# The last chunk's output projection of a selective-scan layer, made in the scan's block instead of one of its own

## The chip, the cores and the metric

The kernel runs on the 8 cores of one Trainium2 chip, without any exchange between them. Each of the four batch rows has two cores: an even core computes the first 2688 positions, an odd core the other 1408, for which it first needs the scan's state at its start. The metric is the device time of the slowest core, in microseconds.

## What is computed

The layer has a selective scan and a small feed-forward part, both on the normalised input. Cut to what the change touches:

```python
x = silu(causal_depthwise_conv(rmsnorm(resid) @ in_w.T))
delta = softplus(x @ wd1.T @ wd2.T + wd2_b)
Bm, Cm = x @ wb.T, x @ wc.T
# per channel e and state n, over time:
h = exp(dt * A) * h + (dt * xt) * bt
y = sum_n h * ct
y = (y + x * W_D) * silu(skip)
return resid + y @ out_w.T          # the output projection
```

There are 2048 channels, which are 16 tiles of 128 (`ET` = 16), 16 states (`NS`), and 1024 output columns (`D`). The sum of everything but `y @ out_w.T` lies in DRAM as `racc` when the scan starts.

## The kernel before

A core's program runs in stages, each a block in which every engine has its own list of instructions and waits on semaphores: feed-forward, input projection, on odd cores the state at their start (`prefix_state`), then `scan_own`, then `project_out`.

`scan_own` cuts the core's positions into chunks of 7 tiles of 128 positions: three chunks of 7 on even cores (`NO` = 21), and one of 7 and one of 4 on odd cores (`NO` = 11). Within a chunk it goes through the 16 channel tiles. A chunk's channel tile is a unit `w`, of `U` in all, and has 16 steps `k`, one for each state: TensorE makes dt * x * B by 64-column products into `s_psu` (`make_u`, L1618), ScalarE makes exp(dt * A) (L1801), VectorE scans over time (L1839), GpSimd multiplies by C (`hcb`, L1880), and TensorE adds the product to the unit's y in `s_psy` (`sum_y`, L1628), four steps behind. VectorE's `gate` (L1812) multiplies y by the silu of the skip branch into `s_ymb`, of which there are two in turn, and SyncE stores it to `sym` in DRAM (`store_y`, L1509). The order on each engine is that of the code; there is no planner.

The output projection takes a tile of 128 positions with all 16 channel tiles, thus 16 accumulating matmuls for each half of 512 columns. For all chunks but the last this is done inside `scan_own`, while the next chunk is scanned: `pieces` gives each unit one half tile, for which SyncE loads `s_ymt` from `sym` and `s_rp` from `racc` (L1552, L1556), TensorE makes the 16 matmuls into `s_pso` (L1669), VectorE adds the `racc` rows (L1817), and SyncE stores them (L1516).

For the last chunk it is `project_out`, a block of its own. SyncE loads a position tile's 16 channel tiles (L1901) and its `racc` rows (L1903) into three buffers in turn; TensorE makes 32 matmuls per position tile into one of three two-bank tiles (L1924); VectorE adds 1024 columns (L1932); SyncE stores 512 KB (L1907, L1911). An odd core has 4 such tiles, an even core 7. `oww`, the output weights, is in SBUF since early in the scan.

Names that the change uses: `xrc` holds the input of the skip matmuls (L1656), `Bd` and `Crep` the B and C operands of the chunk; all three are loaded once per chunk. `s_kp` counts finished skip halves, `s_u` finished `make_u`, `s_hc` GpSimd's products, `s_ym` gates, `s_st` stores of `s_ymb`.

Of the kernel before, what the change touches and what calls it, by code (L numbers as in the profile page):

```python
# [12 lines left out]
ET = E // 128  # L13
# [27 lines left out]
def build_nc():  # L41
# [1340 lines left out]
    def scan_own(NO, first, oww, late):  # L1382
# [96 lines left out]
        piece_at = {w: q for q, (w, tt, cs) in enumerate(pieces)}  # L1479

        with nc.Block(no_gpsimd_drain=True) as blk:
            @blk.sync
            def _(sp):
# [34 lines left out]

                load_x(sp, 0)
# [12 lines left out]
                for w in range(U):  # L1532
                    if w >= 1:
                        store_y(sp, w - 1)
# [31 lines left out]
                store_y(sp, U - 1)  # L1566
# [4 lines left out]
            def _(pe):  # L1571
# [100 lines left out]

                first_delta(pe)
# [3 lines left out]
                for k in range(U * NS + 4):  # L1677
                    w, n = k // NS, k % NS
                    if k < U * NS:
                        if w + 1 < U and n in (1, 4):  # L1680
                            low_delta(pe, w + 1, n // 4)
                        if w + 1 < U and n in (12, 14):
                            turned(pe, w + 1, n // 14)
                        if n == 5 and w > 0:
                            open_y(pe, w)
                        if n in (6, 7, 9, 10):
                            skip(pe, w, n // 9, 4 * (n % 3 == 1))
                        if w in piece_at and n in (11, 13, 15):
                            output(pe, piece_at[w], *{11: (0, 5), 13: (5, 11), 15: (11, ET)}[n])
                        make_u(pe, w, n)  # L1690

                    upto = k - 4
                    if w > 0 and n == 4 and k < U * NS:
                        upto -= 1
                    while summed <= upto:
                        sum_y(pe, summed)
                        summed += 1

# [107 lines left out]
            def _(v):  # L1806
# [36 lines left out]
                gate(v, U - 1)  # L1843

# [37 lines left out]
        return chunks[-1][0] // 128  # L1882


    def project_out(T0, NO, oww):
        ymt = [sb(f"c4_ymt{j}", [128, ET, 128], BF16) for j in range(3)]
        rtile = [sb(f"c4_r{j}", [128, D]) for j in range(3)]
        ps_o = [ps(f"c4_pso{j}", [128, D]) for j in range(3)]
        o_ld = [Sem(nc, f"q_ld{j}") for j in range(3)]
        o_pe = Sem(nc, "o_pe_last")  # L1890
        o_sum = Sem(nc, "o_dve_last")
        o_st = [Sem(nc, f"q_st{j}") for j in range(3)]

        with nc.Block(no_gpsimd_drain=True) as blk:
            @blk.sync
            def _(sp):
                for i, tt in enumerate(range(T0, NO)):
                    if i >= 3:
                        sp.wait_ge(o_pe.sem, i - 2)
                        sp.wait_ge(o_st[i % 3].sem, o_st[i % 3].n)  # L1900
                    sp.dma_start(out=ymt[i % 3][:].rearrange("p a k -> p (a k)"),  # L1901
                                 in_=sym[tt].rearrange("p a k -> p (a k)")).then_inc(o_ld[i % 3].up(16), 16)
                    sp.dma_start(out=rtile[i % 3][:], in_=racc[tt * 128:(tt + 1) * 128, :]).then_inc(  # L1903
                        o_ld[i % 3].up(16), 16)
                    if i >= 2:
                        sp.wait_ge(o_sum.sem, i - 1)
                        sp.dma_start(out=out[(tt - 2) * 128:(tt - 1) * 128, :], in_=rtile[(i - 2) % 3][:]).then_inc(  # L1907
                            o_st[(i - 2) % 3].up(16), 16)
                for i in (NO - T0 - 2, NO - T0 - 1):
                    sp.wait_ge(o_sum.sem, i + 1)  # L1910
                    sp.dma_start(out=out[(T0 + i) * 128:(T0 + i + 1) * 128, :], in_=rtile[i % 3][:]).then_inc(  # L1911
                        o_st[i % 3].up(16), 16)
                for s in o_st:
                    sp.wait_ge(s.sem, s.n)

            @blk.tensor
            def _(pe):
                for i in range(NO - T0):
                    pe.wait_ge(o_ld[i % 3].sem, 32 * (i // 3 + 1))
                    if i >= 3:  # L1920
                        pe.wait_ge(o_sum.sem, i - 2)
                    for et in range(ET):
                        for ds in range(2):
                            mi = pe.matmul(ps_o[i % 3][:, ds * CH:(ds + 1) * CH], ymt[i % 3][:, et, :],  # L1924
                                           oww[:, et, ds * CH:(ds + 1) * CH], start=(et == 0), stop=(et == ET - 1))
                    mi.then_inc(o_pe.up())

            @blk.vector
            def _(v):
                for i in range(NO - T0):  # L1930
                    v.wait_ge(o_ld[i % 3].sem, 32 * (i // 3 + 1))
                    v.tensor_tensor(rtile[i % 3][:], ps_o[i % 3][:], rtile[i % 3][:], ALU.add)._wait_ge(  # L1932
                        o_pe.sem, i + 1).then_inc(o_sum.up())

    def program(NO, NPRE):
# [11 lines left out]
        last = scan_own(NO, NPRE * 128, oww, None if NPRE else late)  # L1947
        free_to(1)
        project_out(last, NO, oww)
# [60 lines left out]
```

## Time and profile before

| | us |
|---|---|
| median of 3 runs | 2843.66 |
| lowest, highest | 2841.51, 2848.74 |
| the profiled execution | 2838.83 |
| its span (slowest core, 1) | 2837.3 |
| spans of the odd cores (1, 3, 5, 7) | 2837.3, 2834.1, 2837.3, 2834.1 |
| spans of the even cores (0, 2, 4, 6) | 2809.2, 2805.9, 2812.1, 2809.7 |

In core 1's span VectorE is busy for 87%, ScalarE and GpSimd for 78% each, TensorE for 69%. The span is the time from a core's first to its last instruction; the execution's time also holds what lies around it. Starts in a timeline count from the start of the core's own span. A row's busy time for matmuls is a model, since they are pipelined: a single one shows 0.38 us where a series of them advances faster than that.

### The profile page before, as it was taken

What the parts mean: (1) busy time and instruction counts of PE and PEld (TensorE: products, weight loads), DVE (VectorE), ACT (ScalarE), POOL (GpSimd) and SP (SyncE); (2) the same over time, 40 slices, a digit from 0 to 9 for tenths busy, and PEclk for the clock granted to TensorE, in tenths of its full rate; (3) what the DMA queues carried; (4) which work ended last, traced back from release to release, by engine and by line L of the source; (5) the groups of instructions that cost most, each with busy time, mean ns of one, the idle gap of its engine ahead of it and who ended that gap; (6) DMA issues with size and microseconds to landing.
All of it is one profiled execution on the core that took longest, in us unless ns stands there. A gap on an engine that the chain in (4) does not pass through costs nothing. (4 is left out here: it accounts for less than half of the span.)

```text
span 2837.3 us, 62766 instructions; the slowest of 8 cores (2805.9 to 2837.3 us)
## 1 busy us (share of the span) xinstructions
PE 1945.2 (69%) x22775; PEld 1247.6 (44%) x22775; DVE 2460.4 (87%) x2444; ACT 2226.0 (78%) x2813; POOL 2221.6 (78%) x1812
## 2 busy tenths in 40 slices
PE   1255788897998656666666666656766776677776
PEld 0133344443444345555555555533433443344443
DVE  6886789966888669999999999969999999899984
ACT  5987677653555579999999999958888888788882
POOL 5776678874467548988888887739999999888983
PEclk9997899999999858777777777768889989788988
DMA  6665659897343481111001101072111101622222
GB/s 208 223 204 190 226 206 303 286 266 253 140 148 139 155 188 37 27 42 31 22 31 31 30 22 31 12 157 87 28 28 40 30 28 37 107 83 74 74 70 97
DMA packets 177841, 311.40 MB, mean 110 GB/s; under 512 B 34981, under 2 KB 98938, under 8 KB 177530
## 3 DMA queue, kind: packets, MB, share of 16 engines
q1 hardware_dynamic: 177530, 307.28, 35.1%
q8 instruction: 192, 3.15, 0.5%
q14 instruction: 119, 0.97, 0.1%
HBM read 216.66 MB, written 90.58 MB: 108 GB/s over the span
## 5 line engine op out<-in xcount | busy, mean ns | idle before, releaser
L1839 DVE TENSOR_TENSOR_SCAN s_hb<-s_ab,h_sb,s_psu 128x896 f32<-128x896 f32 (+1 forms) x512 | 821.5, 1662 | 71.1 <-PE s_psu L1618 53.0
L1880 POOL TENSOR_TENSOR s_hcb<-s_hb,s_Crep 128x896 bf16<-128x896 f32 (+1 forms) x512 | 765.5, 1524 | 83.9 <-DMA s_Crep<-sC 47.2
L1370 DVE SCALAR_TENSOR_TENSOR pf_E<-pf_E,pf_psu 128x1344 f32<-128x1344 f32 x482 | 723.6, 1550 | 46.7 <-PE pf_psu L1202 42.2
L1273 ACT ACTIVATE pf_E<-pf_D,A_sb 128x1344 f32<-128x1344 f32 x482 | 650.2, 1414 | 1.3 <-DVE pf_E L1370 1.1
L1202 PE MATMUL pf_psu<-pf_Bd,pf_dxT 128*128 128x64 bf16 x10080 | 473.7, 213 | 256.7 <-DVE pf_E L1370 254.2
L1202 PEld LDWEIGHTS pf_psu<-pf_Bd,pf_dxT 128*128 128x128 bf16 x10080 | 426.0, 111 | 315.3 <-issue 314.6
L1801 ACT ACTIVATE s_ab<-s_dt,A_sb 128x896 f32<-128x896 f32 (+1 forms) x512 | 439.3, 871 | 35.3 <-DVE s_hb L1839 33.8
L1618 PE MATMUL s_psu<-s_Bd,s_dxT 128*128 128x64 bf16 x5632 | 279.7, 203 | 166.1 <-DVE s_hb L1839 149.5
L1618 PEld LDWEIGHTS s_psu<-s_Bd,s_dxT 128*128 128x128 bf16 x5632 | 239.6, 105 | 307.7 <-issue 287.4
L1628 PE MATMUL s_psy<-s_hcb,eye_sb 128*128 128x512 bf16 (+1 forms) x768 | 266.2, 413 | 50.4 <-POOL s_hcb L1880 47.8
L494 DVE SCALAR_TENSOR_TENSOR w_x<-w_big,w_x 128x1024 f32<-128x1024 f32 (+1 forms) x224 | 259.3, 1157 | 38.2 <-ACT w_big L731 33.6
L896 PE MATMUL c_psx<-wall 128*128 128x512 bf16 (+3 forms) x1280 | 243.1, 345 | 12.5 <-PEq L308 12.5
L450 POOL TENSOR_TENSOR w_x<-w_x,w_sml 128x1024 f32<-128x1024 f32 (+1 forms) x112 | 208.2, 1859 | 45.1 <-DVE w_sml L524 37.9
L443 POOL TENSOR_TENSOR w_q<-w_x,w_sml 128x1024 bf16<-128x1024 f32 (+1 forms) x112 | 208.1, 1858 | 44.3 <-DVE w_x L494 43.9
L1312 POOL TENSOR_SCALAR pf_dt<-pf_dt 128x704 f32<-128x704 f32 (+1 forms) x62 | 116.9, 1885 | 77.0 <-ACT pf_dt L1225 75.7
L896 PEld LDWEIGHTS c_psx<-wall 128*128 128x128 bf16 x1280 | 122.4, 100 | 119.5 <-issue 24.4
L596 PE MATMUL w_pst<-eye_sb,w_q 128*128 128x128 bf16 x858 | 78.6, 244 | 137.8 <-ACT wall L679 71.5
L731 ACT ACTIVATE w_big<-w_x 128x1024 f32<-128x1024 f32 (+1 forms) x112 | 110.9, 990 | 63.8 <-DVE w_x L494 42.9
L1022 POOL CAST c_xcbf<-c_xc 128x896 bf16<-128x896 f32 (+2 forms) x80 | 69.2, 865 | 100.4 <-ACT c_xc L937 99.9
L559 PE MATMUL f_psg<-wall,f_xq 128*128 128x448 bf16 (+1 forms) x528 | 126.5, 386 | 30.7 <-ACT f_h L686 30.3
L1317 POOL TENSOR_TENSOR pf_hl<-pf_dt,pf_xct 128x1344 bf16<-128x1344 f32 x31 | 94.6, 3052 | 61.9 <-ACT pf_dt L1235 61.9
L518 DVE TENSOR_REDUCE w_sml<-w_x 128x64 f32<-128x1024 f32 (+1 forms) x112 | 130.7, 1167 | 12.7 <-DMA w_x<-wg 10.5
(161 smaller groups left out, 3755.2 us busy)
## 6 DMA issues: line engine op xcount, KB each, us to landing
w_xl<-x_pre SPq DMA_DIRECT2D x42, 512.0 KB, 4.4
sxc<-c_xc SPq DMA_DIRECT2D x48, 448.0 KB, 2.6
pf_xct<-sxc SPq DMA_DIRECT2D x32, 672.0 KB, 4.5
racc<-f_r SPq DMA_DIRECT2D x33, 512.0 KB, 5.9
w_x<-wg SPq DMA_DIRECT2D x22, 512.0 KB, 6.3
w_xl<-x_own SPq DMA_DIRECT2D x22, 512.0 KB, 4.5
w_x<-wu SPq DMA_DIRECT2D x22, 512.0 KB, 6.3
f_r<-racc SPq DMA_DIRECT2D x22, 512.0 KB, 7.8
```

The costliest lines, as they stand in the source:

```text
L443: pool.tensor_tensor(wq[c % 3][:, :width(c)].rearrange("p (m k) -> p m k", k=16), x3(c), spread(c, 0), ALU.mult)._wait_ge(w_rd.sem, 2 * (c ...
L450: pool.tensor_tensor(x3(c), x3(c), spread(c, 1), ALU.mult)._wait_ge(w_rc.sem, c + 1).then_inc(w_dv.up())
L494: return v.scalar_tensor_tensor(x, b, BIG + 4.0, x, ALU.max, op)
L896: mi = pe.matmul(ps_x[n % 3][:, g0 * 128:g1 * 128], inw[:, et, kd, :], xrT[:, place + g0:place + g1, kd, :], start=(kd == 0), stop=(kd == 7))
L1202: mi = pe.matmul(ps_u[k % 2][:, b * 64:(b + 1) * 64], dxT[:, tb, :], B5[:, n5, tb % 2, tb // 2, :], start=True, stop=True)
L1273: act.activation(out=Eb[k % NE][:], in_=Db[:, cols(w)], func=AF.Exp, scale=A_sb[:, col:col + 1])._wait_ge(b_cs.sem, w + 1).then_inc(b_E.up())
L1370: v.scalar_tensor_tensor(Eb[k % NE][:], Eb[k % NE][:], 1.0, ps_u[k % 2][:, 0:CW], ALU.mult, ALU.mult, accum_out=acc[:, col, c:c + 1])._wai ...
L1618: mi = pe.matmul(ps_u[k % 2][:, tb * 64:(tb + 1) * 64], dxT[w % 2][:, tb, :], Bd[:, n, tb % 2, tb // 2, :], start=True, stop=True)
L1628: mi = pe.matmul(ps_y[:, c0:c0 + cw], eye_sb[:], hcb[k % 4][:, c0:c0 + cw], start=False, stop=(n == NS - 1))
L1801: act.activation(out=ab[k % 4][:, 0:width(w)], in_=dtile[w % 2][:, 0:width(w)], func=AF.Exp, scale=A_sb[:, col:col + 1])._wait_ge(s_ex.sem ...
L1839: v.tensor_tensor_scan(hb[k % 4][:, 0:width(w)], ab[k % 4][:, 0:width(w)], ps_u[k % 2][:, 0:width(w)], h0_sb[:, col:col + 1], ALU.mult, AL ...
L1880: pool.tensor_tensor(hcb[k % 4][:, 0:wd], hb[k % 4][:, 0:wd], Crep[:, n, 0:wd], ALU.mult)._wait_ge(s_h.sem, k + 1).then_inc(s_hc.up())
```

## The change

`project_out` is gone, and `scan_own` makes the last chunk's projection at the end of its own block.

- SyncE no longer stores the last two units' `s_ymb`. In the last unit, once all skip matmuls have run, it loads the first 14 channel tiles of up to four position tiles into the space of `xrc`, then the `racc` rows of all position tiles into the space of `Crep`, each as soon as GpSimd is through with that part, and on even cores then three more position tiles into the space of `Bd`.
- TensorE takes channel tiles 14 and 15 straight from the two `s_ymb` buffers. A step `g` is a half tile of 512 columns with 16 matmuls; the steps use eight banks in turn: `s_psz`, `s_pso`, the four halves of the two `s_psu`, and the two of `s_psy`. Steps 0 and 1 are made, without their last matmul, between the last four `sum_y`; steps 2 and 3 without their last matmul behind them; then TensorE waits for the last gate, makes the four last matmuls, and goes on with step 4.
- VectorE adds 512 columns per step after the last gate, and SyncE stores 256 KB per step.

```diff
+        NP, NL, T0, KEPT = len(pieces), chunks[-1][1] // 128, chunks[-1][0] // 128, ET - 2
+        xr_flat, bd_flat, c_flat = [xrc[:].rearrange("p t a b -> p (t a b)"),
+                                    Bd[:].rearrange("p n h j k -> p (n h j k)"),
+                                    Crep[:].rearrange("p n t -> p (n t)")]
+        ys = [(xr_flat if i < 4 else bd_flat)[:, i % 4 * KEPT * 128:(i % 4 + 1) * KEPT * 128].rearrange(
+            "p (a k) -> p a k", k=128) for i in range(NL)]
+        rs = [c_flat[:, i * 2 * D:(i + 1) * 2 * D].bitcast(F32) for i in range(NL)]
...
+        last_bank = [ps_z[:], ps_o[:]] + [t[:, h * CH:(h + 1) * CH] for t in (ps_u[0], ps_u[1], ps_y) for h in range(2)]
+        steps = [(i, h) for i in range(NL) for h in range(2)]
...
+                def last_loads(sp):
+                    sp.wait_ge(s_kp.sem, 2 * U)
+                    for j in range(2):
+                        sp.wait_ge(s_st[j].sem, s_st[j].n)
+                    for i in range(min(4, NL)):
+                        sp.dma_start(out=ys[i], in_=sym[T0 + i][:, 0:KEPT, :]).then_inc(y_ld[i][0].up(16), 16)
+                    for i in range(NL):
+                        sp.wait_ge(s_hc.sem, NS * (U - 1) + min(NS, -(-(i + 1) * 2 * D // C2)))
+                        sp.dma_start(out=rs[i], in_=racc[(T0 + i) * 128:(T0 + i + 1) * 128, :]).then_inc(
+                            r_ld[i][0].up(16), 16)
+                    for i in range(4, NL):
+                        sp.wait_ge(s_u.sem, NS * U)
+                        sp.dma_start(out=ys[i], in_=sym[T0 + i][:, 0:KEPT, :]).then_inc(y_ld[i][0].up(16), 16)
+
+                def last_stores(sp):
+                    for g, (i, h) in enumerate(steps):
+                        sp.wait_ge(o_sum.sem, NP + g + 1)
+                        sp.dma_start(out=out[(T0 + i) * 128:(T0 + i + 1) * 128, h * CH:(h + 1) * CH],
+                                     in_=rs[i][:, h * CH:(h + 1) * CH]).then_inc(o_st[g % 2].up(16), 16)
...
-                    if w >= 1:
+                    if 1 <= w < U - 1:
                         store_y(sp, w - 1)
...
-                store_y(sp, U - 1)
+                last_loads(sp)
+                last_stores(sp)
...
+                def last_output(pe, g, e0, e1):
+                    i, h = steps[g]
+                    if e0 == 0:
+                        pe.wait_ge(y_ld[i][0].sem, y_ld[i][1])
+                        if g == 0:
+                            pe.wait_ge(s_Te.sem, 2 * U)
+                            pe.wait_ge(s_ow.sem, 16)
+                            pe.wait_ge(s_ym.sem, U - 1)
+                        if g == 1:
+                            pe.wait_ge(s_sk.sem, 3 * U - 1)
+                        if g >= 8:
+                            pe.wait_ge(o_sum.sem, NP + g - 7)
+                    for et in range(e0, e1):
+                        x = ys[i][:, et, :] if et < KEPT else ymb[et % 2][:, i * 128:(i + 1) * 128]
+                        mi = pe.matmul(last_bank[g % 8], x, oww[:, et, h * CH:(h + 1) * CH],
+                                       start=(et == 0), stop=(et == ET - 1))
                     if e1 == ET:
                         mi.then_inc(o_pe.up())
...
+                    else:
+                        last_output(pe, n // 2, 8 * (n % 2), (8, ET - 1)[n % 2])
...
+                for g in (2, 3):
+                    last_output(pe, g, 0, ET - 1)
+                pe.wait_ge(s_ym.sem, U)
+                for g in range(4):
+                    last_output(pe, g, ET - 1, ET)
+                for g in range(4, len(steps)):
+                    last_output(pe, g, 0, ET)
...
                 gate(v, U - 1)
+                for g, (i, h) in enumerate(steps):
+                    if h == 0:
+                        v.wait_ge(r_ld[i][0].sem, r_ld[i][1])
+                    r = rs[i][:, h * CH:(h + 1) * CH]
+                    v.tensor_tensor(r, last_bank[g % 8], r, ALU.add)._wait_ge(o_pe.sem, NP + g + 1).then_inc(o_sum.up())
...
-        last = scan_own(NO, NPRE * 128, oww, None if NPRE else late)
-        free_to(1)
-        project_out(last, NO, oww)
+        scan_own(NO, NPRE * 128, oww, None if NPRE else late)
```

The new `else` belongs to `if k < U * NS` in TensorE's loop: the loop's four turns behind the last `make_u`, in which before only `sum_y` stood. Line numbers of the changed code are higher: the sum's 1628 is 1662, `make_u`'s 1618 is 1652, and the new projection's matmul is 1721.

What stands on TensorE on an odd core, from the last product of the last unit on, before (`s_hcb0` to `s_hcb3` are the four buffers of GpSimd's products, `c4_ymt` the loaded tiles):

```order
L1618 MATMUL s_psu1_227<-s_Bd_197,s_dxT1_208 128x64 x8
L1628 MATMUL s_psy_228<-s_hcb3_217,eye_sb 128x512
L1628 MATMUL s_psy_228<-s_hcb0_214,eye_sb 128x512
L1628 MATMUL s_psy_228<-s_hcb1_215,eye_sb 128x512
L1628 MATMUL s_psy_228<-s_hcb2_216,eye_sb 128x512
L1628 MATMUL s_psy_228<-s_hcb3_217,eye_sb 128x512
L1481 UNCONDITIONAL_BRANCH
L1916 UNCONDITIONAL_BRANCH
L1924 MATMUL c4_pso0_237<-c4_oww_196,c4_ymt0_231 128x512 x32
L1924 MATMUL c4_pso1_238<-c4_oww_196,c4_ymt1_232 128x512 x32
L1924 MATMUL c4_pso2_239<-c4_oww_196,c4_ymt2_233 128x512 x32
L1924 MATMUL c4_pso0_237<-c4_oww_196,c4_ymt0_231 128x512 x32
```

and now, from the sum behind the last product to the last sum:

```order
L1662 MATMUL s_psy_219<-s_hcb3_208,eye_sb 128x512
L1721 MATMUL s_psz_220<-c4_oww_187,s_xrc_211 128x512 x8
L1662 MATMUL s_psy_219<-s_hcb0_205,eye_sb 128x512
L1721 MATMUL s_psz_220<-c4_oww_187,s_xrc_211 128x512 x6
L1721 MATMUL s_psz_220<-c4_oww_187,s_ymb0_209 128x512
L1662 MATMUL s_psy_219<-s_hcb1_206,eye_sb 128x512
L1721 MATMUL s_pso_221<-c4_oww_187,s_xrc_211 128x512 x8
L1662 MATMUL s_psy_219<-s_hcb2_207,eye_sb 128x512
L1721 MATMUL s_pso_221<-c4_oww_187,s_xrc_211 128x512 x6
L1721 MATMUL s_pso_221<-c4_oww_187,s_ymb0_209 128x512
L1662 MATMUL s_psy_219<-s_hcb3_208,eye_sb 128x512
L1721 MATMUL s_psu0_217<-c4_oww_187,s_xrc_211 128x512 x14
```

The half tiles 0 and 1, without the matmul for channel tile 15, moved ahead of the last four sums. Behind them stands now:

```order
L1721 MATMUL s_psu0_217<-c4_oww_187,s_ymb0_209 128x512
L1721 MATMUL s_psu0_217<-c4_oww_187,s_xrc_211 128x512 x14
L1721 MATMUL s_psu0_217<-c4_oww_187,s_ymb0_209 128x512
L1721 MATMUL s_psz_220<-c4_oww_187,s_ymb1_210 128x512
L1721 MATMUL s_pso_221<-c4_oww_187,s_ymb1_210 128x512
L1721 MATMUL s_psu0_217<-c4_oww_187,s_ymb1_210 128x512 x2
L1721 MATMUL s_psu1_218<-c4_oww_187,s_xrc_211 128x512 x14
L1721 MATMUL s_psu1_218<-c4_oww_187,s_ymb0_209 128x512
L1721 MATMUL s_psu1_218<-c4_oww_187,s_ymb1_210 128x512
```

Two more half tiles come ahead of the four matmuls that read `s_ymb1`, the last gate's result. On SyncE, the end of an odd core's list before:

```order
L1556 DMA s_rp1_225<-racc 128x512
L1509 DMA sym<-s_ymb0_218 128x4x128
L1516 DMA out<-s_rp1_225 128x512
L1509 DMA sym<-s_ymb1_219 128x4x128
L1481 UNCONDITIONAL_BRANCH
L1895 UNCONDITIONAL_BRANCH
L1901 DMA c4_ymt0_231<-sym 128x2048
L1903 DMA c4_r0_234<-racc 128x1024
L1901 DMA c4_ymt1_232<-sym 128x2048
L1903 DMA c4_r1_235<-racc 128x1024
L1901 DMA c4_ymt2_233<-sym 128x2048
L1903 DMA c4_r2_236<-racc 128x1024
```

and now:

```order
L1529 DMA out<-s_rp0_215 128x512
L1585 DMA s_ymt_214<-sym 128x2048
L1589 DMA s_rp1_216<-racc 128x512
L1529 DMA out<-s_rp1_216 128x512
L1537 DMA s_xrc_211<-sym 128x1792 x4
L1540 DMA s_Crep_189<-racc 128x1024 x4
L1549 DMA out<-s_Crep_189 128x512 x8
L1494 UNCONDITIONAL_BRANCH
```

The two stores to `sym` left the list, and eight loads, `s_xrc<-sym` and `s_Crep<-racc`, take the place of those behind the block's change, with no store of `out` between them.

## Rows read from the trace of the kernel before

**Rows 1.** Cores view: span and mean granted TensorE clock of each core.
```profile
core 1: 2837.3 us, clock 0.850
core 2: 2805.9 us, clock 0.908
...
core 4: 2812.1 us, clock 0.915
```

**Rows 2.** Chain that ended last, core 1: start us, duration us, what.
```profile
2803.01 29.84 PE c_pso L1924 x128
```

**Rows 3.** Timeline of core 1: start us, duration us, engine, line, operation, count.
```profile
2788.74 0.38 PE L1628 MATMUL s_psy<-s_hcb,eye_sb 128*128 128x512 bf16 x1
...
2790.10 3.49 POOL L1880 TENSOR_TENSOR s_hcb<-s_hb,s_Crep 128x512 bf16<-128x512 f32 x3 [0.50 <-DVE s_hb L1839]
...
2790.57 1.47 PE L1628 MATMUL s_psy<-s_hcb,eye_sb 128*128 128x512 bf16 x3
...
2793.74 0.59 PE L1628 MATMUL s_psy<-s_hcb,eye_sb 128*128 128x512 bf16 x1 [0.58 <-POOL s_hcb L1880]
2794.36 0.69 DVE L1812 TENSOR_TENSOR s_ymb<-s_psy,s_skt 128x512 bf16<-128x512 f32 x1 [2.00 <-PE s_psy L1628]
...
2797.63 0.32 SPq L1901 DMA_DIRECT2D c_ymt<-sym  x1
...
2803.01 29.83 PE L1924 MATMUL c_pso<-c_oww,c_ymt 128*128 128x512 bf16 x128 [8.69 <-DMA c_r<-racc]
...
2825.98 1.23 DVE L1932 TENSOR_TENSOR c_r<-c_pso,c_r 128x1024 f32<-128x1024 f32 x1 [5.68 <-PE c_pso L1924]
...
2832.88 1.23 DVE L1932 TENSOR_TENSOR c_r<-c_pso,c_r 128x1024 f32<-128x1024 f32 x1 [5.68 <-PE c_pso L1924]
2834.18 0.33 SPq L1911 DMA_DIRECT2D out<-c_r  x1
```

**Rows 4.** Windows view of core 1: PE, PEld, DVE, ACT, POOL busy us; clock; DMA share, GB/s.
```profile
2790.00:2795.00 5.00, 3.04 (x13) 0.87 (x13) 3.00 (x4) 0.00 (x0) 3.46 (x3) 0.51 0.02 5
2803.00:2807.30 4.30, 4.29 (x11) 1.56 (x12) 0.00 (x0) 0.00 (x0) 0.00 (x0) 0.51 0.95 386
2807.30:2833.00 25.70, 25.55 (x119) 11.34 (x117) 3.79 (x4) 0.00 (x0) 0.00 (x0) 1.00 0.28 103
```

**Rows 5.** Timeline of core 1, TensorE alone, two units earlier.
```profile
2704.89 0.58 PE L1618 MATMUL s_psu<-s_Bd,s_dxT 128*128 128x64 bf16 x8 [0.56 <-DVE s_hb L1839]
...
2711.69 0.40 PE L1618 MATMUL s_psu<-s_Bd,s_dxT 128*128 128x64 bf16 x8
```

**Rows 6.** Timeline of core 1: the last skip matmuls, and seven scans in a row.
```profile
2459.29 8.52 DVE L1839 TENSOR_TENSOR_SCAN s_hb<-s_ab,h_sb,s_psu 128x512 f32<-128x512 f32 x7 [0.71 <-PE s_psu L1618]
...
2780.05 8.31 DVE L1839 TENSOR_TENSOR_SCAN s_hb<-s_ab,h_sb,s_psu 128x512 f32<-128x512 f32 x7 [0.70 <-PE s_psu L1618]
...
2783.10 0.60 PE L1656 MATMUL s_pso<-s_xrc,s_skw 128*128 128x256 bf16 x4
```

**Rows 7.** DMA issues of core 1 by stretch and by tile: count, KB, us to landing.
```profile
c_ymt<-sym SPq DMA_DIRECT2D x3, 512.0 KB, 5.7
...
sym<-s_ymb SPq DMA_DIRECT2D x1, 128.0 KB, 2.0
...
DMA to landing us min/median/max: 3.5/4.8/7.3
...
out<-c_r SPq DMA_DIRECT2D x1, 512.0 KB, 2.6
...
out<-s_rp SPq DMA_DIRECT2D x1, 256.0 KB, 3.4
...
L1552 SPq DMA_DIRECT2D s_ymt<-sym x14: 320/381/391, 2457.2 to 2754.2; - x14
```

**Rows 8.** Lines view of core 1, VectorE, 2690 to 2838, forms kept apart.
```profile
L1817 DVE TENSOR_TENSOR s_rp<-s_pso,s_rp 128x512 f32<-128x512 f32 x4 | 2.7, 666 | 0.0
```

**Rows 9.** Windows view, 700 to 715, of core 1; columns as above.
```profile
700.00:715.00 15.00, 14.82 (x78) 7.34 (x77) 14.57 (x13) 9.39 (x14) 7.23 (x27) 1.00 0.35 138
```

More of the change, by code:

```diff
@@ L1479, in scan_own @@
         piece_at = {w: q for q, (w, tt, cs) in enumerate(pieces)}
+        NP, NL, T0, KEPT = len(pieces), chunks[-1][1] // 128, chunks[-1][0] // 128, ET - 2
[5 more added lines that the diff above has]
+        rs = [c_flat[:, i * 2 * D:(i + 1) * 2 * D].bitcast(F32) for i in range(NL)]
+        y_ld = [(s_C[i], 16 * NCK + 16) if i < 4 else (s_ld[i - 4], 16 * len(range(i - 4, U, 3)) + 16)
+                for i in range(NL)]
+        r_ld = [(s_bd[i], 64 * (NCK + (first > 0) * (1 + i // 3)) + 16) if i < 4 else (s_xr, 16 * NCK + 16) if i == 6
+                else (o_r[i - 4], 16 * len(pieces[i - 4::2]) + 16) for i in range(NL)]
+        last_bank = [ps_z[:], ps_o[:]] + [t[:, h * CH:(h + 1) * CH] for t in (ps_u[0], ps_u[1], ps_y) for h in range(2)]
+        steps = [(i, h) for i in range(NL) for h in range(2)]
         with nc.Block(no_gpsimd_drain=True) as blk:
@@ L1671, in output @@
                         mi.then_inc(o_pe.up())
+                def last_output(pe, g, e0, e1):
[14 more added lines that the diff above has]
+                                       start=(et == 0), stop=(et == ET - 1))
+                    if e1 == ET:
+                        mi.then_inc(o_pe.up())
                 first_delta(pe)
@@ L1881, in _ @@
                         s_h.sem, k + 1).then_inc(s_hc.up())
[L1882 to L1933, printed above, removed]
```

## Prediction, made before the changed kernel ran

> **What bounds the kernel now.** I read the cores first. The odd cores end last, core 1 at 2837.3 us, the even ones at 2805.9 to 2812.1 [rows 1]. So only the odd cores' end counts as long as the even cores stay under it. The chain that ended last on core 1 is short: a load, 29.84 us of output projection on TensorE [rows 2], and one add. The timeline ahead of it shows what the page cannot [rows 3]: the last sums over the states start at 2790.57 and, waiting for GpSimd in between, run to 2794.33, VectorE's gate ends at 2795.05, its result is stored, the loads of the next block leave from 2797.63 on, and the first matmul of the projection starts at 2803.01. Between 2794.3 and 2803.0 TensorE does nothing, and between 2791 and 2794.3 little. Then come 128 matmuls, which nothing interrupts: VectorE's adds stand 6.905 us apart, which is 32 matmuls of 0.2158 us [rows 3]. The end is bound by TensorE with an empty start.
>
> The profiled execution took 2838.83 us with a span of 2837.3. It was shorter than the median of the runs shown, 2843.66. I make the sum against the profiled one and take the difference from the median.
>
> **TensorE's start, gain.** In the changed code the first of the three sums at 2790.57, for the fifth state from the end, still stands right behind the last product; it starts at the same time and at the lower clock takes 0.43. So the first moved matmul can start at 2791.0 instead of 2803.01: 12.0 us earlier. It needs the first load, of which below, and two banks whose readers (the copy of the turned product, the copy of the skip) ran microseconds before.
>
> **TensorE's work, same.** The 128 matmuls of 512 columns remain 128. Now four sums stand among them, so 132 x 0.2158 = 28.5 us are to be done from 2791.0 on, against 27.6 before. That costs 0.9. GpSimd's last three products end at 2791.3, 2792.4 and 2793.6 (three in 3.49 from 2790.10 [rows 3]), and no sum is reached before its product: 8, 7, 8 and 7 matmuls stand ahead of them, and even at the higher clock these are 1.7 us each. The price of that is that the last sum comes late, as the 34th matmul, at about 2801.1 with the clock's loss below; the gate (0.69) then ends at 2801.8. Who waits for it are the four closing matmuls behind another 30, reached at 2807.6. So the cover is 5.8 us, and the gate, which before led the chain, costs nothing.
>
> **The clock, a loss.** The granted clock of a core's tail is at the lower of its two levels, 1.2 GHz, from 2790 to 2795 (mean 0.51) [rows 4]. It fell there while TensorE waited for the scan: 0.38 for a 512-column matmul at 2788.74, 0.59 at 2793.74 [rows 3]. In an earlier unit it did the same with TensorE partly busy: eight products took 0.58 at 2704.89, and again 0.40 at 2711.69 [rows 5], so it lay low for about 6.8 us. In the tail it fell at about 2789.7, so I let it rise at 2796.5: 5.5 us of the moved work run at half rate, which loses 2.75 us. Bounds: it rises 4.3 us after TensorE becomes busy, as it did after 2803.01 [rows 4], a loss of 2.1; or the low state lasts until 2799, a loss of 4. I take 2.75, since that row has the same engine state ahead of it. The loss in the trace was 29.83 - 27.62 = 2.2. TensorE then ends at 2791.0 + 28.5 + 2.75 = 2822.2, against 2832.86.
>
> **Loads.** Removed are the two last stores of the gated rows (the second one, about 2795.1 to 2797.6, was on the chain) and the change of blocks. Added ahead of the tail: SyncE waits until the unit's last skip matmuls have run (they end at 2783.70 [rows 6]) and then issues four loads of 448 KB and four of 512 KB, at 0.4 to 0.5 each. The older stores, for which it waits too, left at least a unit earlier. The first load leaves at 2783.8. Six loads of 512 KB that left together landed in a median of 5.7 us, the loads of that tile in 3.5 to 7.3 [rows 7]. So it lands between 2787.3 and 2791.1, most likely at 2788.5, ahead of 2791.0. Nothing that another engine needs is queued behind SyncE's waits there: the last half tile's store is issued ahead of them. The second tile's load is first needed at about 2801, the racc rows at 2807.8. Their other cost could be a slower scan. VectorE's scans lead the last unit; seven of them took 8.52 us from 2459.29 on, beside a load of 512 KB issued at 2457.2, and 8.31 from 2780.05 on without one [rows 6, 7]. So I take 0 and keep 1 us as the bound.
>
> **The end.** Behind the last matmul stood an add of 1024 columns (1.225) and a store of 512 KB (issued 2834.18, 2.6 to landing, 0.5 to the span's end). Now there are an add of 512 columns (0.666, the same form as line 1817's) and a store of 256 KB [rows 3, 7, 8]. No row shows such a store alone; 128 KB landed in 2.0, 512 KB in 2.6, and 256 KB beside other transfers in 3.4. I take 2.2, since the last store is alone, with the bounds 2.0 and 3.4. 4.44 becomes 0.02 + 0.67 + 0.06 + 2.2 + 0.5 = 3.45: a gain of 1.0 (bounds -0.2 and 1.2). The four earlier adds, 2.7 us together, are done by 2810.5, ahead of the fifth group at about 2811.9.
> The Trainium skill ("DMA: Bandwidth & Descriptors", section "Anatomy of one DMA") fits a transfer issued by GpSimd as about 2.0 us plus its bytes at 436 GB/s; an estimate by that is 2.6 us for 256 KB and 3.2 for 512 KB, where the trace has 2.6 for the latter. By it the store's difference would be 0.6, not 0.4, and the sum 0.2 us better.
>
> **Sum.** 12.0 - 0.9 - (2.75 - 2.2) + 1.0 = 11.6 us. The span becomes 2825.7, the execution 2827.2, and against the median 2843.66 - 11.6 = 2832.1; I say 2832. The even cores have the same change with 224 matmuls and more to gain; even unchanged, their longest, 2812.1, stays 13 us below. With the bounds of the terms the gain is 9 to 13.5.
>
> **Rivals.** (a) The loads share the DMA engines and land together. For it: they leave within 4 us, 3.93 MB in all, and the DMA moved 386 GB/s at 0.95 busy in such a burst [rows 4]. That is 10.2 us, so the first tile would be there at about 2796, 5 us late; TensorE would wait with the sums behind it. The gain would be 6.6 and the time 2837. Against it: the first projection matmul started 5.4 us after the first of six loads was issued, long before their 3 MB were through. 10 in 100.
> (b) Slower than before: the clock stays at 1.2 GHz. At half rate each matmul costs another 0.2158. If all 132 ran so, 28.5 us would be lost and not 2.75, and the time would be 2843.7 + 14.1 = 2858. It decides when more than 13 + 11.6 / 0.2158 = 67 of the 132 run low. For it: from 2803.0 to 2807.3 it was at 0.51 with TensorE busy throughout, so being busy does not lift it at once. Against it: from 2807.3 on, in the same 128 matmuls, it was 1.00 without a break [rows 4]. 4 in 100.
> (c) The four cores of a die slow each other when their dense stretches meet. At the granted mean of 0.85 that core 1 has over its span [rows 1], a matmul would take 0.254 instead of 0.2158, and the 132 of them 5.0 us more: a gain of 6.6, 2837. For it: the even cores end with the same kind of stretch, at most 31 us ahead of the odd ones [rows 1], and both stretches move. Against it: in 700 to 715 the cores had TensorE busy for 14.8 to 15.0 of 15 us at a granted clock of 1.00, core 1 and the seven others alike [rows 9]; and the even cores move by more than the odd ones do, so the stretches stay apart. 3 in 100.
> The mechanism of (c) is also a rule of the Trainium skill ("TensorE: Matmul & The Clock Gate", section "Seeing it yourself"), by which a die goes to 13/16 of the clock once three of its cores run dense matmuls. An estimate by its 13/16 is 0.2656 per matmul, 6.6 us more, 2838.7. The stretch in rows 9 does not agree with it.
> (d) The change doesn't start early: TensorE gets to the moved matmuls only behind the last sum, at 2794.3. The sums are then behind it, so it ends 1.9 us later than forecast (2794.3 + 27.6 + 2.2): a gain of 9.7, 2834. Against it: the order has 30 of the moved matmuls ahead of that sum. 4 in 100.
>
> **How the numbers follow.** A measurement of this kernel can tell about 0.3%, 8.5 us, from no change. Forecast 76 in 100, of which 5 fall short of 8.5 us; (a) 10, (b) 4, (c) 3, (d) 4, nothing named 3 (2 within, 1 slower). Faster 71 + 4 = 75; within 0.3% 5 + 10 + 3 + 2 = 20; slower 5. The range reaches from a gain of 13.5 and 3 us of spread in the medians, 2826.5, over (a), (c) and (d) to 2839.5.
>
> **What would show it.** On core 1: the first projection matmul at about 2791.0, ahead of the last sums; the gate's end at about 2802; no idle TensorE up to 2822; the clock low until about 2796.5; adds 3.45 us apart; a span of 2825.7, odd cores still last. Wrong if TensorE waits for a load at its first moved matmul, if the clock falls again, or if the scans of the last unit are longer than 1.3 us.

## The result, and the profile after

| | before | changed |
|---|---|---|
| median of 7 runs, us | 2842.14 | 2829.91 |
| ratio, 95% interval | | 0.9952, 0.9939 to 0.9965 |
| profiled execution / its span | 2838.83 / 2837.3 | 2829.91 / 2828.3 |
| odd cores' spans (1, 3, 5, 7) | 2837.3, 2834.1, 2837.3, 2834.1 | 2821.0, 2828.3, 2818.6, 2816.7 |
| longest even core | 2812.1 | 2801.4 |

The kernel is 13.6 us faster by the ratio, 12.2 by the medians; 11.6 were forecast. In some executions of any of these kernels a die (cores 0 to 3 or 4 to 7) runs at a lower granted clock and ends later; the ratios leave such executions out, and where a profile caught one, the text names the cores that it is read from.

The spans by core, which answer to [rows 1]:

```profile
core 1: 2821.0 us, clock 0.851
core 2: 2801.4 us, clock 0.911
core 3: 2828.3 us, clock 0.844
core 4: 2794.5 us, clock 0.913
core 5: 2818.6 us, clock 0.853
...
core 7: 2816.7 us, clock 0.855
```

The odd cores still end last, but now they differ by 11.6 us where they differed by 3.2. To separate the tail from what comes ahead, I count it from the first matmul of the scan's last product (2790.17 on core 1 before) to the end of the core's span. It was 47.13, 46.43, 47.82 and 46.86 us on the four odd cores, mean 47.1, and is now 34.37, 34.22, 35.00 and 34.43, mean 34.5: 12.6 us less. (The first expectations below count from the product's last matmul and so say 46.8 and 34.2.) The timeline of core 3, now the slowest, answers to [rows 3]; the changed code's `make_u` is L1652, the sum L1662, the projection L1721, the gate L1874, the add L1910, the loads L1537 and L1540, the stores L1549:

```profile
2787.79 1.74 SPq L1537 DMA_DIRECT2D s_xrc<-sym  x4
...
2789.62 2.52 SPq L1540 DMA_DIRECT2D s_Crep<-racc  x4
...
2794.01 3.49 POOL L1947 TENSOR_TENSOR s_hcb<-s_hb,s_Crep 128x512 bf16<-128x512 f32 x3 [0.51 <-DVE s_hb L1901]
...
2794.08 0.59 PE L1652 MATMUL s_psu<-s_Bd,s_dxT 128*128 128x64 bf16 x8 [0.66 <-DVE s_hb L1901]
...
2794.48 0.61 PE L1662 MATMUL s_psy<-s_hcb,eye_sb 128*128 128x512 bf16 x1
...
2794.89 3.48 PE L1721 MATMUL s_psz<-c_oww,s_xrc 128*128 128x512 bf16 x8
...
2798.20 0.38 PE L1662 MATMUL s_psy<-s_hcb,eye_sb 128*128 128x512 bf16 x1
...
2803.60 0.38 PE L1662 MATMUL s_psy<-s_hcb,eye_sb 128*128 128x512 bf16 x1
...
2804.01 0.69 DVE L1874 TENSOR_TENSOR s_ymb<-s_psy,s_skt 128x512 bf16<-128x512 f32 x1 [7.74 <-PE s_psy L1662]
...
2810.29 0.38 PE L1721 MATMUL s_psz<-c_oww,s_ymb 128*128 128x512 bf16 x1
...
2811.47 14.79 SPq L1549 DMA_DIRECT2D out<-s_Crep  x8
...
2821.71 0.69 DVE L1910 TENSOR_TENSOR s_Crep<-s_psy,s_Crep 128x512 f32<-128x512 f32 x1 [2.76 <-PE s_psy L1721]
...
2825.17 0.69 DVE L1910 TENSOR_TENSOR s_Crep<-s_psy,s_Crep 128x512 f32<-128x512 f32 x1 [2.76 <-PE s_psy L1721]
```

The first moved matmul starts 0.81 us behind the start of the last product (2794.89 and 2794.08), without a wait in its row; 8, 7, 8 and 7 of them stand between the sums. The gate ends at 2804.70, and the closing matmul that needs it starts at 2810.29. From 2794.89 to the last add at 2825.17 TensorE has no gap. The tail of the chain that ended last, in place of [rows 2]:

```profile
2795.09 3.27 PE s_psz L1721 x8
2803.98 6.47 PE s_psu L1721 x30
...
2818.22 6.92 PE s_psy L1721 x32
```

The windows of core 3 answer to [rows 4], with its columns: the last stretch ahead of full speed, and the rest of TensorE's work. The clock is at the lower level in the whole first window and, read in windows of half a microsecond, up to 2798.1, and at the full one from there on.

```profile
2794.89:2797.50 2.61, 2.61 (x8) 0.96 (x7) 1.39 (x2) 0.00 (x0) 2.58 (x3) 0.50 1.03 419
2797.50:2825.00 27.50, 27.50 (x127) 12.30 (x125) 5.25 (x8) 0.00 (x0) 0.01 (x1) 0.99 0.28 104
```

The last store, alone on the queues, and the eight loads, whose burst [rows 7] could only bound:

```profile
out<-s_Crep SPq DMA_DIRECT2D x1, 256.0 KB, 2.0
...
s_Crep<-racc SPq DMA_DIRECT2D x4, 512.0 KB, 9.4
s_xrc<-sym SPq DMA_DIRECT2D x4, 448.0 KB, 6.0
```

### The profile page after: what moved, and what is told of

Read it like the earlier page. It is cut to its first block and busy times, and to the rows that moved or that the text cites. A ratio compares the mean times of both kernels' runs of the same rounds, so it can differ in the third digit from the quotient of the medians.

```text
span 2828.3 us, 62770 instructions; the slowest of 8 cores (2794.2 to 2828.3 us)
## 1 busy us (share of the span) xinstructions
PE 1961.9 (69%) x22775; PEld 1265.4 (45%) x22775; DVE 2462.0 (87%) x2448; ACT 2230.5 (79%) x2813; POOL 2222.1 (79%) x1812
## 5 line engine op out<-in xcount | busy, mean ns | idle before, releaser
L1901 DVE TENSOR_TENSOR_SCAN s_hb<-s_ab,h_sb,s_psu 128x896 f32<-128x896 f32 (+1 forms) x512 | 821.5, 1662 | 70.2 <-PE s_psu L1652 50.2
L1202 PE MATMUL pf_psu<-pf_Bd,pf_dxT 128*128 128x64 bf16 x10080 | 489.9, 216 | 244.6 <-DVE pf_E L1370 242.2
L1202 PEld LDWEIGHTS pf_psu<-pf_Bd,pf_dxT 128*128 128x128 bf16 x10080 | 441.6, 113 | 304.0 <-issue 303.5
L1652 PE MATMUL s_psu<-s_Bd,s_dxT 128*128 128x64 bf16 x5632 | 278.3, 203 | 166.2 <-DVE s_hb L1901 148.5
L1652 PEld LDWEIGHTS s_psu<-s_Bd,s_dxT 128*128 128x128 bf16 x5632 | 238.0, 104 | 306.3 <-issue 286.8
L1662 PE MATMUL s_psy<-s_hcb,eye_sb 128*128 128x512 bf16 (+1 forms) x768 | 263.3, 408 | 50.0 <-POOL s_hcb L1947 47.9
L494 DVE SCALAR_TENSOR_TENSOR w_x<-w_big,w_x 128x1024 f32<-128x1024 f32 (+1 forms) x224 | 259.2, 1157 | 39.7 <-ACT w_big L731 35.4
L518 DVE TENSOR_REDUCE w_sml<-w_x 128x64 f32<-128x1024 f32 (+1 forms) x112 | 130.7, 1167 | 11.9 <-DMA w_x<-wg 9.7
```

What stands on the lines that cost most here:

```text
L494: return v.scalar_tensor_tensor(x, b, BIG + 4.0, x, ALU.max, op)
L1202: mi = pe.matmul(ps_u[k % 2][:, b * 64:(b + 1) * 64], dxT[:, tb, :], B5[:, n5, tb % 2, tb // 2, :], start=True, stop=True)
L1652: mi = pe.matmul(ps_u[k % 2][:, tb * 64:(tb + 1) * 64], dxT[w % 2][:, tb, :], Bd[:, n, tb % 2, tb // 2, :], start=True, stop=True)
L1662: mi = pe.matmul(ps_y[:, c0:c0 + cw], eye_sb[:], hcb[k % 4][:, c0:c0 + cw], start=False, stop=(n == NS - 1))
L1901: v.tensor_tensor_scan(hb[k % 4][:, 0:width(w)], ab[k % 4][:, 0:width(w)], ps_u[k % 2][:, 0:width(w)], h0_sb[:, col:col + 1], ALU.mult, AL ...
```

## The experiments

The edits are given against the changed kernel, if nothing else is said.

**The changed kernel once more.**

> The changed kernel once more, beside the variants. Measure used in all runs: the tail, from the start of the scan's last product to the end of the span, as the mean of the four odd cores (46.8 us in the kernel before, 34.2 in the changed one; single cores within 0.8 of the mean). Theory A (the gain is the tail's, the rest of the span is untouched and only scatters by some us per core): tail 34.2, time 12 to 14 us below the kernel before, ratio 0.995 to 0.996. Rival B (part of the measured gain came from an earlier stage): the last product starts earlier than in the kernel before in the mean of the odd cores, by more than 1 us again.

The ratio was 0.9950 (0.9931 to 0.9970), the tails 34.40, 34.23, 34.21 and 34.25, mean 34.3. So the mean tail repeats within 0.2 us. Rival B's mark was hit here: the last products start at 2784.6 in the mean of the odd cores, and at 2788.6 in the kernel before. A second profile of the kernel before tells how much such a mean scatters.

**The kernel before, again.**

> The kernel before, unchanged, for a second profile of it. Theory A: the odd cores' tails are 46.4 to 47.8 again; the place at which the tail starts scatters by 5 us or more from core to core and run to run, as in the profiles of all changed kernels (last product between 2778 and 2800), since that comes from the stages ahead. Rival B (the change makes the cores drift apart, or makes an earlier stage shorter): the odd cores' last products lie within 3 us of each other as in the first profile, near 2788.6.

Against the kernel before itself the ratio was 1.0014 (0.9990 to 1.0038). Tails 47.04, 47.10, 47.03 and 47.48, mean 47.2. The last products start at 2783.96, 2787.90, 2791.37 and 2791.42, a spread of 7.5 us. Their mean is 2788.7, as in the first profile (2788.6); in the eight profiles of the changed kernel and of its variants that leave the unit's steps at the same length it lies between 2784.6 and 2791.8, with a mean of 2788.9. So the narrow spread in the first profile (3.2 us of the odd cores' spans) was a chance draw, and rival B's drifting cores fall. Its other half, a stage ahead that got shorter, is not shown, but not excluded either: the changed kernel's own two means are 2786.6 and 2784.6, and only the variants bring the mean of the eight up. In the runs timed beside the repeats, the odd cores' mean span is 2836.8 for the kernel before (13 runs) and 2822.7 for the changed one (9 runs). That is 14.1, or 1.5 us more than the tails give. The runs' own means scatter by 2.7 and 3.4 us, which leaves a standard error of about 1.4 us on the difference. In the seven variants below the same count also exceeds the tails, by 0.2 to 2.0 us, though against the same runs of the kernel before. What the remainder is, and whether it is one, stays open.

**The moved half tiles behind the sums.**

```diff
-                    else:
-                        last_output(pe, n // 2, 8 * (n % 2), (8, ET - 1)[n % 2])
...
-                for g in (2, 3):
+                for g in range(4):
                     last_output(pe, g, 0, ET - 1)
```

> Half tiles 0 to 3 all stand behind the last sum, none among the last four sums. Theory A: TensorE idles between the sums as before and starts the projection 3.4 us later than in the changed kernel, but has the 4 sums behind it (0.9 us at full rate) and the gate ends 6.7 us sooner; the tail is 34.2 + 3.4 - 1.7 (sums that ran at the lower clock there) = 36.1 us, or up to 37 if the clock then rises later. Rival C (the four sums' delay had a price, since the gate comes late): the tail is 34.2 or shorter.

Ratio to the kernel before 0.9955 (0.9940 to 0.9970), tails 36.21, 36.85, 36.26 and 37.41, mean 36.7: 2.2 to 2.4 us more than the changed kernel's. The first moved matmul starts at +4.01 instead of +0.81, 3.2 us later, and has four sums fewer among the rest (0.9). The gate ends at +4.88 and not at +10.8, and that gives nothing: 3.2 less 0.9 is the whole difference. Theory A holds, C falls. In the time of the whole kernel the two cannot be told apart.

**The loads behind the last gate.** The edit above, and

```diff
                     sp.wait_ge(s_kp.sem, 2 * U)
+                    sp.wait_ge(s_ym.sem, U)
```

> As in the run with the half tiles behind the last sum, and the loads leave only when the last gate has ended. What remains of the change is one block instead of two, the last two channel tiles from SBUF, and half tiles in eight banks. Theory A: the store's 2.5 us between gate and loads is gone, the loads still take 3.5 to 5 us to the first matmul, which starts 4.5 us behind the gate's end instead of 8.0; the end is 1.3 us shorter as in the changed kernel. Tail 46.8 - 3.5 - 1.3 = 42.0. Rival H (the change of blocks itself cost the time ahead of the loads): the same start, but the first load would leave at once behind the gate in both; told apart by the time from gate to first load, 2.6 us before.

Tails 41.34, 41.71, 42.78 and 42.61, mean 42.1. The first load leaves 0.2 us behind the gate, and the first matmul follows 3.9 us behind that. So the early start of the loads is worth 42.1 - 36.7 = 5.4 us, and what is left of the change 47.1 - 42.1 = 5.0. The start and the tail are near what theory A said, but between it and rival H this run cannot choose, since the store and the change of blocks are both gone here. To see how much of these 5.0 is the stored result's way and how much the change of blocks, the stores were put back.

**The same, with the stores waited for.**

```diff
-                    if 1 <= w < U - 1:
+                    if w >= 1:
                         store_y(sp, w - 1)
...
+                store_y(sp, U - 1)
                 last_loads(sp)
```

> As the run with late loads, in one block, but the last two units' results are stored to DRAM too, and the loads wait until the stores have landed. Nothing reads them. Theory A (the 2.6 us from the gate's end to the first load in the kernel before is the store's way): first load 2.4 to 2.6 us behind the gate, tail 42.1 + 2.3 = 44.4. Rival H (the change of blocks is part of these 2.6 us): first load 2.0 us or less behind the gate, since a store of 128 KB lands in 2.0.

Read from cores 1 and 3. SyncE's timeline of core 3, whose gate ended at 2790.15:

```profile
2790.23 0.37 SPq L1522 DMA_DIRECT2D sym<-s_ymb  x1
2792.28 1.74 SPq L1538 DMA_DIRECT2D s_xrc<-sym  x4
```

The first load leaves 2.13 us behind the gate, against 2.58 before. So the store is 1.9 of the 2.4 us saved and the change of blocks about 0.45. Both theories had a part right: A's 2.4 was too much, H's small price is there. The tails are 44.65 and 45.33, 3.3 and 3.6 us above the same cores' with late loads. Beside the 1.9 of the store, 1.4 us of it on core 1 are matmuls that ran at the lower clock, and on core 3 0.5 of this kind and 1.2 of the load's way: its first matmul came 5.06 us behind the first load (3.83 with late loads), that of core 1 3.80. No run tells what makes this way longer.

**The last two channel tiles through DRAM.** The last two units' results are stored, and loaded again into `s_ymt`; TensorE waits for them where it waited for the gate.

```diff
+                def load_tile(sp, j):
+                    sp.dma_start(out=ymt[:, 7 * j:7 * j + NL, :], in_=sym[T0:T0 + NL, :, KEPT + j, :].rearrange(
+                        "t p k -> p t k")).then_inc(o_ld.up(16), 16)
...
+                def last_tile(sp):
+                    store_y(sp, U - 1)
+                    sp.wait_ge(s_st[(U - 1) % 2].sem, s_st[(U - 1) % 2].n)
+                    sp.wait_ge(o_ld.sem, 16 * NP + 16)
+                    load_tile(sp, 1)
...
-                        x = ys[i][:, et, :] if et < KEPT else ymb[et % 2][:, i * 128:(i + 1) * 128]
+                        if et >= KEPT and g < 4:
+                            pe.wait_ge(o_ld.sem, 16 * (NP + 1 + et - KEPT))
+                        x = ys[i][:, et, :] if et < KEPT else ymt[:, 7 * (et - KEPT) + i, :]
```

> The changed kernel, but the last two units' results are stored and loaded again as in the kernel before, into the earlier projections' buffer. Theory A: the last one comes back 0.1 + 2.0 + about 4 us after the gate's end, and TensorE needs it 5.6 us after the gate's end, so it waits 0.5 to 2 us: tail 34.7 to 36.2. Rival I (the two tiles from SBUF are what gives most of the gain, as the store and the load stood on the chain before): tail above 38.

Ratio 0.9948 (0.9932 to 0.9964), tails 32.44, 34.35, 35.08 and 34.28, mean 34.0. No wait appeared on the last result, and both theories missed: SyncE issued the store at 2799.09 and the load at 2801.18, the load landed in 2.3, thus at 2803.5, and the first matmul that needs channel tile 15, the first of the four closing ones, starts at 2804.60, without a wait.

SyncE on core 3 of this run, and the load's landing:

```profile
2799.09 0.37 SPq L1522 DMA_DIRECT2D sym<-s_ymb  x1
2801.18 0.37 SPq L1533 DMA_DIRECT2D s_ymt<-sym  x1
...
s_ymt<-sym SPq DMA_DIRECT2D x1, 128.0 KB, 2.3
```

TensorE there; the first row is still half tile 3's matmul for channel tile 14, the two behind it are closing ones:

```profile
2804.38 0.38 PE L1735 MATMUL s_psu<-c_oww,s_ymt 128*128 128x512 bf16 x1
2804.60 0.38 PE L1735 MATMUL s_psz<-c_oww,s_ymt 128*128 128x512 bf16 x1
2804.82 0.38 PE L1735 MATMUL s_pso<-c_oww,s_ymt 128*128 128x512 bf16 x1
```

With the half tiles 2 and 3 as cover, taking the last two channel tiles from SBUF gives nothing here: the load was there 1.1 us before it was needed. (Core 1 has the short tail because its clock did not fall, of which next.)

**The clock.** 16 matmuls without a use keep TensorE busy in the last unit.

```diff
+                        if w == U - 1 and n in (11, 13, 15):
+                            if n == 11:
+                                pe.wait_ge(s_Te.sem, 2 * U)
+                            for et in range(*{11: (0, 5), 13: (5, 11), 15: (11, ET)}[n]):
+                                pe.matmul(ps_z[:], ymt[:, et, :], oww[:, et, 0:CH], start=True, stop=True)
                         make_u(pe, w, n)
```

> The changed kernel with 16 extra matmuls of 512 columns whose result nothing reads (bank of half tile 0, before it is used), 5, 6 and 5 of them in the last unit's steps 11, 13 and 15. Theory F (the clock falls before the tail because TensorE waits for the scan, and this costs 1.8 us of the tail): no matmul of the tail runs at half rate, tail 32.4. Rival G (the clock's low state comes in any case at this place): tail 34.2.

Tails 32.39, 32.45, 32.45 and 32.46: 2.0 us less than the changed kernel, with a spread of 0.07 us where its two profiles have 0.8 and 0.2. Windows of core 1 here, from just ahead of the first moved matmul (2791.68) on:

```profile
2789.00:2794.00 5.00, 5.00 (x44) 2.34 (x41) 3.94 (x4) 1.87 (x3) 4.47 (x5) 1.00 1.03 409
2794.00:2820.00 26.00, 26.00 (x122) 11.72 (x120) 5.25 (x8) 0.00 (x0) 0.54 (x1) 1.00 0.28 107
```

and of core 1 of the changed kernel, whose first moved matmul starts at 2787.44:

```profile
2786.00:2791.00 5.00, 4.37 (x18) 1.93 (x19) 2.83 (x3) 0.40 (x1) 3.52 (x4) 0.51 1.03 413
2791.00:2817.00 26.00, 26.00 (x122) 11.72 (x120) 5.25 (x8) 0.00 (x0) 0.00 (x0) 1.00 0.23 86
```

Theory F holds. The low state of the changed kernel's tail comes from TensorE's waiting in the last unit's steps, where no half tile stands, and costs 2.0 us. Two comparable runs, 2834.0 and 2824.0 us, are too few for a ratio of whole times. The last unit did not get longer: from its residual add to the last product 19.2 to 19.7 us on the four cores, 19.5 to 19.7 in the changed kernel.

**The end in one piece.** The last position tile is added with one instruction of 1024 columns and stored with one DMA of 512 KB.

```diff
...
+                    if i == NL - 1:
+                        if h == 1:
+                            whole = ps_y if g % 8 == 7 else ps_u[1]
+                            v.tensor_tensor(rs[i], whole[:], rs[i], ALU.add)._wait_ge(
+                                o_pe.sem, NP + g + 1).then_inc(o_sum.up())
+                        continue
```

> The changed kernel, but the last position tile is added as 1024 columns and stored as 512 KB, as in the kernel before. Theory A: from TensorE's last matmul to the span's end 4.4 us instead of 3.15, tail 34.2 + 1.2 = 35.4. Rival J (the end got shorter only through the smaller add): tail 34.8, and the store lands after the same time in both.

Ratio 0.9971 (0.9953 to 0.9989). From the start of the last add to the span's end it takes 4.31, 4.32, 4.34 and 4.26 us, against 3.13 to 3.20: 1.15 us more. 0.55 of this is the add, so 0.6 is the store, and J, which had the store land after the same time, falls. The mean tail is 34.9, not the 35.4 of theory A, since core 3's clock rose early (33.76; the others 34.97 to 35.56).

**A version that does more ahead of the last product.** `s_ymt` is free in the last unit. The first position tile is loaded into it at the unit's start, and half tile 0 is made in the steps where the other units have one.

```diff
...
+        ys[0] = ymt[:, 0:KEPT, :]
...
+                        if w == U - 1 and n in (11, 13, 15):
+                            last_output(pe, 0, *{11: (0, 5), 13: (5, 10), 15: (10, ET - 1)}[n])
                         make_u(pe, w, n)
...
-                        last_output(pe, n // 2, 8 * (n % 2), (8, ET - 1)[n % 2])
+                    elif n < 2:
+                        last_output(pe, 1, 8 * n, (8, ET - 1)[n])
+                    else:
+                        if n == 2:
+                            pe.wait_ge(s_h.sem, U * NS - 1)
+                        last_output(pe, 2, 8 * (n - 2), (8, ET - 1)[n - 2])
```

> The first position tile is loaded into the buffer of the earlier projections (free in the last unit) and half tile 0, without its last matmul, is made inside the last unit's steps 11, 13 and 15, where other units have a half tile; half tiles 1 and 2 stand among the last sums. Theory A: 15 matmuls fewer behind the last product, 3.2 us, and the clock perhaps stays up, up to 1.8 us; the last unit's scans cost up to 0.4 us more, ahead of the measured tail. Tail 29.2 to 31.0, time 3 to 5 us below the changed kernel. Rival D (TensorE is not what bounds the tail): the tail stays at 34. Rival E (the extra matmuls delay the last unit's products and the scan): the last unit grows by 3 us or more and the time is that of the changed kernel.

Ratio to the kernel before 0.9922 (0.9897 to 0.9946). Tails 29.10, 29.12, 29.11 and 29.02: 5.4 us less than the changed kernel, of which 15 x 0.2158 = 3.2 is work moved and 2.0 the clock, which stayed up (theory A had allowed 1.8 for it). The last unit kept its length (19.2 to 19.8 us). By the tail this version beats both kernels, and by the odd cores' mean span too, 2816.8 us (4 runs) against 2822.7; the intervals of its ratio and the changed kernel's still overlap. D and E fall.

**Still more of it.** Half tile 0 in steps 5, 8 and 11, and

```diff
+                        if w == U - 1 and n in (13, 15):
+                            last_output(pe, 1, *{13: (0, 5), 15: (5, 11)}[n])
```

> Half tile 0 in the last unit's steps 5, 8 and 11, and 11 matmuls of half tile 1 in its steps 13 and 15 (its bank is free once the skip branch is copied out); 26 of the 128 matmuls stand ahead of the last product instead of 15. The tail is counted from the first matmul of the scan's last product to the span's end, mean of the odd cores: 47.1 in the kernel before, 34.5 and 34.3 in the changed one, 29.1 with 15 matmuls in the unit. Theory A (TensorE's work behind the last product is the tail): 11 x 0.2158 = 2.4 less, tail 26.7, time 2 us below that of the run with 15. Rival E (the unit's steps have no room left): the last unit, from its first product to its last, grows by more than 1 us over the 20 us that it has without extra matmuls.

Tails of cores 1, 3 and 5: 26.71, 26.63 and 26.67, as theory A says to 0.1. Core 7 has 31.69: its granted clock was 0.81 from 2814 to the end, where the other three had 1.00, so it is not counted. The last unit took 19.7 us on core 3. The ratio to the kernel before is 0.9929 (0.9911 to 0.9948), in another set of runs: its last step of 2.4 us does not show in whole times.

## Why the prediction was right

The forecast rested on the tail alone, and the tail did nearly what it said: 12.6 us against 11.6. Two terms were off, the clock, which had the wrong sign, and the end, which was too small. Both errors made the forecast too low, so they do not cancel. Whole times gave 12.2 to 14.1 us, and what they show beyond the tails was not in it.

- **TensorE's start**: 12.0 us forecast. The first moved matmul starts 0.41 us behind the start of the last sum ahead of it (2794.48), as said; from the last product it is +0.81 where it was +12.55 to +12.84, mean 12.66: 11.9 measured.
- **TensorE's work**: 0.9, and it is 0.9. The last sum starts at +9.5 to +10.3, the gate ends 5.6 us ahead of the matmul that needs it (5.8 forecast). The run with the matmuls behind the sums shows that the late gate is free.
- **The clock**: this term failed. I had it cost 0.55 us more than before (2.75 against 2.2). Beyond 28.5 us for the 132 matmuls the four cores needed 1.9, 1.7, 2.5 and 1.9 us, mean 2.0; before, by the same count, 2.2, 1.8, 3.1 and 2.3, mean 2.4. So it gained 0.3. The low state's length, 6.8 us from an earlier unit, held on all four cores: on core 3, for one, it fell at 2791.3 and rose at 2798.1. What I took wrongly was its start, 0.5 us ahead of the last product: there it was 2.5, 2.8, 1.2 and 2.5 us ahead, so 3.2 to 4.8 us of the moved work fell into it and not 5.5. One row of one core gave a phase that differs from core to core; it did so before the change too, where the last product took 0.59 and 0.58 us on cores 1 and 7 and 0.39 on cores 3 and 5.
- **The loads**: in time, and without a price for the scans (seven in 8.51 us beside them on core 3). The first left 7.1 us ahead of its matmul. That burst was slower than the six loads I looked at, 6.0 and 9.4 us to landing in the median; rival (a)'s condition, one tile arriving with all others, still did not come about.
- **The end**: 3.45 us forecast behind TensorE, 3.13 to 3.20 measured from the add's start; the store landed in 2.0, as 128 KB had, and not in 2.2. 1.3 gained instead of 1.0. An estimate by the Trainium skill ("DMA: Bandwidth & Descriptors", section "Anatomy of one DMA"), whose fit is for transfers that GpSimd issues, is 2.6 us for 256 KB, above what this store from SyncE took.
- **The sum**: 11.9 - 0.9 + 0.3 + 1.3 = 12.6, the difference of the tails; forecast 11.6, measured in whole times 13.6. The slowest core's span was forecast at 2825.7, and is 2828.3, on another core: core 3 began its tail 6.4 us later than in the profile before. Taking the gain from the median rather than placing the end of a core's span was what kept this out of the forecast.
- **The bounds**: "9 to 13.5" does not follow from the bounds of the terms. They are 2.1 to 4 for the clock, -0.2 to 1.2 for the end and up to 1 for the scans, and add up to a gain of 8.2 to 12.5; the 12.6 of the tails lies just outside, with the end's 1.3 above its bound.
- **The rivals**: the clock did not stay low (b). The start was early (d). The cores did not slow each other (c): the granted clock was at its full level in the dense stretch, and the last two adds there are 3.46 us apart, 0.216 a matmul. By the 13/16 of the Trainium skill ("TensorE: Matmul & The Clock Gate", section "Seeing it yourself") that would have been an estimated 0.266. A state of that size does occur: on core 7 of the last variant's profile, at a granted clock of 0.81, the last two adds are 4.20 us apart, 0.262 a matmul. The stretch that I held against (c) did not show it, and no run here tells what brings it on.

What the parts are worth, from the tails: 5.4 us the early loads, 2.3 the matmuls among the sums, 1.3 the half-size end, 1.9 the way of the stored result, about 0.45 the change of blocks, which makes 11.3 of 12.6. Of the 1.3 the run with the whole tile shows 1.15. The rest, about 1.2, is the load's way to the first matmul, 5.2 us before in the mean of the odd cores and 3.9 in the run with late loads. Before, TensorE waited for the first `racc` rows too, but that alone does not explain it, as core 3 of the run with the stores waited for had 5.06 without that wait. Its cause stays open.

## What to carry to other kernels

When a stage ends with an idle engine that waits for stores, loads and a barrier, look for the part of the next stage that needs none of the late results, and put it into the gaps of the stage's last steps: its work is the same, and only its place counts. Cover made in this way can make other measures superfluous: with 30 matmuls ahead of the first that needs the last result, it might as well have gone through DRAM. Measure such a change on the stretch itself, from a marker ahead of it to the end, over all cores: the mean tail repeated within 0.2 us, where whole times scatter by several.

## What the runs showed of the hardware

A store of 128 KB and the load of the same bytes back took 2.1 and 2.3 us, issue to issue and to landing. In the last unit of the scan TensorE waits about 0.6 us for VectorE ahead of most products, and its granted clock fell there, 1.2 to 2.8 us ahead of the last product on the four odd cores of one profile; it came back 6.8 us later on each of them. 16 useless matmuls of 0.22 us each, put into those waits, kept it up and made the tail 2.0 us shorter, without a longer unit. On a core whose granted clock was 0.81 the closing matmuls were 0.262 us apart instead of 0.216.
